# Turned queries and keys leave PSUM by kind: six wide copies in place of twelve narrow ones

**Trace summary.** The page is one execution under the profiler, slowest core; times in us unless marked ns, Lnnn a source line. Parts: engine busy times, 40 slices in busy tenths (PEclk is TensorE's granted clock), DMA queues, the critical chain, the costliest instruction groups (busy, mean ns, idle before and its releaser), DMA issues.

```text
span 117.2 us, 2108 instructions; the slowest of 8 cores (115.9 to 117.2 us)
## 1 busy us (share of the span) xinstructions
PE 103.4 (88%) x746; PEld 84.9 (72%) x746; DVE 84.6 (72%) x239; ACT 59.2 (50%) x131; POOL 33.4 (28%) x71
## 2 busy tenths in 40 slices
PE   6997998698989898989989969989876999899991
PEld 4766877676667567979979847859766798678870
DVE  5733658796877978899999996357997951474761
ACT  5051017947626432499978884715078175113800
POOL 7500677000000000089996772006303600000000
PEclk9999999999999999999999999999999999999998
DMA  3999999800000000000000000000000000000001
GB/s 76 115 276 268 335 307 318 305 19 0 0 6 0 0 0 0 0 3 0 8 0 0 0 0 0 6 0 3 0 0 0 0 6 0 0 0 6 0 0 45
DMA packets 1420, 6.16 MB, mean 53 GB/s; under 512 B 305, under 2 KB 770, under 8 KB 1154
## 3 DMA queue, kind: packets, MB, share of 16 engines
q1 hardware_dynamic: 1266, 5.90, 17.9%
q10 hardware_dynamic: 144, 0.13, 0.4%
HBM read 5.90 MB, written 0.13 MB: 51 GB/s over the span
## 4 chain that ended last, share of the span: by engine, by line
PE 48%; DVE 35%; ACT 8%; issue 6%; POOL 1%; DVEq 0%; ACTq 0%
PE bank L615 8%; DVE z_s L1061 6%; PE bank L354 4%; PE bank L450 3%; DVE negmax L943 3%; PE bank L477 3%; PE bank L673 3%; DVE Kp L938 3%; PE bank L608 2%; DVE stats L971 2%; PE bank L715 2%; PE bank L560 2%; DVE Qs L935 1%; PE bank L442 1%; ACT ET L783 1%
## 5 line engine op out<-in xcount | busy, mean ns | idle before, releaser
L354 PE MATMUL bank<-drive_in 128*128 128x256 bf16 x192 | 26.5, 282 | 1.1 <-DVE drive_in L876 1.1
L330 POOL TENSOR_TENSOR h_s<-ET 128x256 f32<-128x256 f32 x25 | 17.6, 729 | 33.4 <-ACT ET L837 33.4
L837 ACT ACTIVATE ET<-z_s,l2w 128x512 f32<-128x512 f32 x32 | 20.3, 710 | 3.6 <-DVE z_s L1061 3.6
L354 PEld LDWEIGHTS bank<-drive_in 128*128 128x128 bf16 x192 | 19.0, 101 | 4.1 <-DVE drive_in L876 1.1
L615 PE MATMUL bank<-h_s,W 128*128 128x256 f32 x64 | 17.6, 386 | 1.8 <-DVE h_s L1049 1.4
L1061 DVE TENSOR_TENSOR z_s<-bank,PB 128x1024 f32<-128x1024 f32 (+1 forms) x17 | 18.6, 1150 | 0.0
L615 PEld LDWEIGHTS bank<-h_s,W 128*128 128x128 f32 x64 | 10.5, 189 | 3.6 <-DVE h_s L1049 2.5
L608 PE MATMUL bank<-XN_C,W_hi 128*128 128x256 f32 x32 | 12.6, 394 | 0.0
L943 DVE TENSOR_REDUCE negmax<-bank 128x2 f32<-128x512 f32 (+1 forms) x16 | 8.5, 585 | 1.9 <-PE bank L419 1.2
L610 PE MATMUL bank<-XN_lo,W_hi 128*128 128x256 f32 x32 | 8.9, 283 | 0.0
L608 PE MATMUL bank<-XN_C,W_lo 128*128 128x256 f32 x32 | 8.9, 278 | 0.0
(11 more groups left out here) (252 smaller groups left out, 200.3 us busy)
## 6 DMA issues: line engine op xcount, KB each, us to landing
W<-in_W SPq DMA_DIRECT2D x2, 2048.0 KB, 15.2
exw<-in_exw SPq DMA_DIRECT2D x1, 836.0 KB, 19.2
l3w<-in_l3w SPq DMA_DIRECT2D x1, 304.0 KB, 5.0
l1w<-in_l1w SPq DMA_DIRECT2D x1, 256.5 KB, 4.8
xs<-in_x ACTq DMA_DIRECT2D x1, 128.0 KB, 2.5
out<-out_s SPq DMA_DIRECT2D x1, 128.0 KB, 1.7
wd<-in_wd SPq DMA_DIRECT2D x1, 64.5 KB, 2.7
Sdown<-in_Sdown SPq DMA_DIRECT2D x1, 32.0 KB, 20.6
```

The costliest lines, as they stand in the source:

```text
L330: nc.gpsimd.tensor_tensor(h_s[:, f % H_RING, :], g_s[:, f % G_RING, 0, :], g_s[:, f % G_RING, 1, :], ALU.add).then_inc(s_hp, 1)
L354: nc.tensor.matmul(bank[b][:, 0:N], drive_in[:, 0:P], drive_in[:, :], start=True, stop=True)
L837: nc.scalar.activation(g_s[:, f % G_RING, :, :], z_s[:, f // 2 % Z_RING, f % 2, :, :], ACT.Gelu, bias=b1[:, f:f + 1]).then_inc(s_g, 1)
```

**Timings so far.**

| what | value |
|---|---|
| time, median of 3 runs | 118.99 us (118.65 to 119.2) |
| time of the profiled execution | 118.97 us |
| its span on the slowest core (core 4) | 117.2 us; the others 115.9 to 116.7 |
| busy: TensorE / VectorE / ScalarE / GpSimd | 103.4 / 84.6 / 59.2 / 33.4 us |
| chain that ended last | TensorE 48%, VectorE 35%, ScalarE 8%, issue 6% |
| `Kp` copies on the chain (L938) / `Qs` copies (L935) | 3% / 1% |
| granted TensorE clock, mean of the cores | 0.996 to 1.0 |

**Task.**

```python
x = conv_attention(x)                       # L0: one head, softmax over 256 keys
x = x + attention8(group_norm(x))           # L1: 8 heads of 16, all 256 keys
t = tokens(x)
t = t + self_attention(layer_norm(t))       # L2
t = t + ffn(layer_norm(t))                  # L2: 8 experts x 512, top-2 weights
t = t + windowed_attention(layer_norm(t))   # L3: 8 heads of 16, RMS norm, rope, window 32
t = t + moe(layer_norm(t))                  # L3: 8 experts x 64, top-2

# inside L1 and L3, for each head:
logits = q @ k.T / sqrt(16)                 # L3: only keys i-31 .. i
out = softmax(logits) @ v
```

**Modification.** The transposes of a tile `t` go first through the queries of all eight heads, into one bank, and then through the keys of all eight, into the next. Before, each bank held queries and keys of four heads. A copy out of PSUM now takes 512 columns. VectorE makes the two `Qs` copies (one per tile) and the last `Kp` copy (tile 1, upper 64 partitions); ScalarE makes the other three `Kp` copies. In tile 1 both engines read bank 6, each its own 64 partitions. TensorE waits for the copies of both engines ahead of the first score; before, it waited for VectorE's there, and for ScalarE's ahead of the first transposed score (`scoresT`). The wait for the kept values moves to the keys of tile 1.

```diff
@@ -488,17 +488,15 @@
                     drive(f"l{L}_prep", 7)
 
                     for t in range(NT):
-                        if t == 1:
-                            pe.wait_ge(s_v[L], 1)
-                        for g in range(2):
-                            for kind in range(2):
-                                pe.wait_ge(s_hi[L], 2 * t + kind + 1)
-                                pe.wait_ge(s_lo[L], 2 * t + kind + 1)
-                                for b in range(2):
-                                    first = HPB * (2 * g + b)
-                                    ins = nc.tensor.transpose(bank[3 + 2 * t + g][:, T(2 * kind + b)],
-                                                              qk_T[:, t, kind, first:first + HPB, :, :].rearrange("p h r d -> p (h r d)"),
-                                                              ident[:, :])
+                        for kind in range(2):
+                            if t == 1 and kind == 1:
+                                pe.wait_ge(s_v[L], 1)
+                            pe.wait_ge(s_hi[L], 2 * t + kind + 1)
+                            pe.wait_ge(s_lo[L], 2 * t + kind + 1)
+                            for b in range(BLOCKS):
+                                ins = nc.tensor.transpose(bank[3 + 2 * t + kind][:, T(b)],
+                                                          qk_T[:, t, kind, HPB * b:HPB * (b + 1), :, :].rearrange("p h r d -> p (h r d)"),
+                                                          ident[:, :])
                             ins.then_inc(s_qkT[L], 1)
                     drive(f"l{L}_after_qkt", 7)
                     if L == 3:
@@ -507,10 +505,10 @@
                     pe.wait_ge(s_picks, len(picks) + 1)
                     if L == 1:
                         pe.wait_ge(s_kzero, 2)
-                    pe.wait_ge(s_QKv[L], 3 * NT)
+                    pe.wait_ge(s_QKv[L], 3)
+                    pe.wait_ge(s_QKa[L], 3)
                     for u in range(0, 3):
                         scores(u)
-                    pe.wait_ge(s_QKa[L], 3 * NT)
                     for u in range(0, 3):
                         scoresT(u)
                     scores(3)
@@ -763,13 +761,10 @@
                             nc.scalar.copy(to.bitcast(F32R), x[:, kind, :, None, :].broadcast_to([P, HEADS, 2, HD])).then_inc(s_hi[L], 1)
                     if L == 1:
                         keep_v(L)
-                    for t in range(NT):
+                    for t, i in ((0, 0), (0, 1), (1, 0)):
                         act.wait_ge(s_qkT[L], 2 * t + 2)
-                        qk = bank[4 + 2 * t][:, :].rearrange("p (c b n) -> p c b n", c=2, b=2)
-                        nc.scalar.copy(Qs[:, 2:4, T(t)], qk[:, 0, :, :]).then_inc(s_QKa[L], 1)
-                        for i in range(HPB):
-                            half = slice(i * SLOT, (i + 1) * SLOT)
-                            nc.scalar.copy(Kp[half, 4 + i:8:2, T(t)], qk[half, 1, :, :]).then_inc(s_QKa[L], 1)
+                        half = slice(i * SLOT, (i + 1) * SLOT)
+                        nc.scalar.copy(Kp[half, i:HEADS:2, T(t)], bank[4 + 2 * t][half, :].rearrange("p (b n) -> p b n", b=BLOCKS)).then_inc(s_QKa[L], 1)
                     meanwhile()
                     width = 2 * (KEYS if windowed else N)
 
@@ -931,11 +926,9 @@
                                                     ALU.subtract).then_inc(s_lo[L], 1)
                     for t in range(NT):
                         dve.wait_ge(s_qkT[L], 2 * t + 1)
-                        qk = bank[3 + 2 * t][:, :].rearrange("p (c b n) -> p c b n", c=2, b=2)
-                        nc.vector.tensor_copy(Qs[:, 0:2, T(t)], qk[:, 0, :, :]).then_inc(s_QKv[L], 1)
-                        for i in range(HPB):
-                            half = slice(i * SLOT, (i + 1) * SLOT)
-                            nc.vector.tensor_copy(Kp[half, i:4:2, T(t)], qk[half, 1, :, :]).then_inc(s_QKv[L], 1)
+                        nc.vector.tensor_copy(Qs[:, :, T(t)], bank[3 + 2 * t][:, :].rearrange("p (b n) -> p b n", b=BLOCKS)).then_inc(s_QKv[L], 1)
+                    dve.wait_ge(s_qkT[L], 2 * NT)
+                    nc.vector.tensor_copy(Kp[SLOT:P, 1:HEADS:2, T(1)], bank[6][SLOT:P, :].rearrange("p (b n) -> p b n", b=BLOCKS)).then_inc(s_QKv[L], 1)
                     width = 2 * (KEYS if windowed else N)
                     for g, us in enumerate(MAX_GROUPS):
                         for u in us:
```

More of the change, by code:

```diff
@@ L195, in build @@
          s_oT, s_oTs, s_y) = ({L: sem(f"l{L}_{n}") for L in (1, 3)} for n in (
-            "qk_projected", "v", "v_kept", "hi", "lo", "qkT", "QK_low_heads", "QK_high_heads", "scores", "negmax", "shift_split", "shiftT", "shift_kept",
+            "qk_projected", "v", "v_kept", "hi", "lo", "qkT", "QK_kept_vector", "QK_kept_act", "scores", "negmax", "shift_split", "shiftT", "shift_kept",
             "scoresT", "exp", "PV", "o_low_kept", "o_high_kept", "o_turned", "o_scaled", "oT", "oT_kept", "y"))
```

**Outcome.** The kernel needs nearly the same time, 0.4% less.

The changed kernel takes 118.40 us (median of 7 runs, 118.38 to 118.72), the kernel before 118.94 us (median of 7, 118.65 to 119.2). The ratio is 0.996, with a 95% interval of 0.9943 to 0.9978: 0.54 us by the medians.

What follows compares the result with a forecast made beforehand. Copies out of PSUM were taken to bound this stage. Ending them earlier should gain about 0.15 us in layer 1 and 0.18 to 0.3 in layer 3, together 0.33 to 0.45, giving 118.6 us, range 118.2 to 119.05.

Steps and rivals of the forecast that it cites:

- Copies: Layer 1: three 512-column copies, 0.69 us each on VectorE and 0.59 on ScalarE, end at 21.31 and 21.28, not 21.45 us.
- The same 0.14 us of lag: TensorE's first score follows the last copy by 0.14 us as before; layer 1 scores start about 0.15 us earlier.
- Layer 3: ScalarE's copies end by 88.81 us, TensorE starts at 88.99 instead of 89.13; gain 0.18 us, or up to 0.3.
- Nothing else on the chain changes: Outside the copy stages of layers 1 and 3 the chain stays as it was; the whole gain is 0.33 to 0.45 us.
- The rival, that two engines reading one bank hold each other up: Bank 6: last copies run serially, each layer loses about 0.69 us, about 120.0 us; slower by over 0.5% had chance 0.10.

**Why the prediction came out near, and which steps failed.**

The forecast was 118.6 us, most likely within 0.5% of before, in a range of 118.2 to 119.05. Measured were 118.40 us after 118.94, a ratio of 0.996 (0.9943 to 0.9978). The time lies in the range, but most of the 0.54 us came from a place that the forecast didn't name, so that it lies there is in good part luck.

**The main cause.** The change takes three instructions from ScalarE's stream ahead of the feed-forward stage of L2. In that stage VectorE makes the gated products (`z_s`), ScalarE takes their GELU, and GpSimd sums the two halves (`h_s`), 25 of 32 times; VectorE makes the other seven sums. With three instructions fewer the first GELU starts 0.79 us after the first gated product and no longer 1.11 us after it. GpSimd's sums then stand some 0.05 us earlier against VectorE's (the one under way had started 0.02 to 0.05 us ahead of VectorE's first sum, under 0.03 us on seven of the eight cores; now 0.05 to 0.08 us), and VectorE's first sum, which on three of eight cores waited out one more GpSimd sum (1.68 to 1.70 us in place of 1.00), no longer does. That is 0.68 us on the cores that it hits (26.45 us for the whole stage in place of 25.77), and the slowest core is the metric. Cores with the late GELU and a short sum need 25.77 us too, so the late GELU costs nothing else. That the place in ScalarE's stream does it is shown by crossing the two parts. The narrow copies, with only three copies of one column added on ScalarE, took 118.53 us where the kernel before took 118.97; the wide copies, with the same three added, took 118.85 us, against 118.40 without them. So the place is worth 0.44 to 0.45 us with either kind of copy. Over all cores profiled at the full clock, those with the GELU at 1.09 to 1.12 us had the long sum 6 times in 28, and those with it at 0.79 us 0 times in 24. At a clock of 0.90 it stood on 1 core of 4 with the late GELU (narrow copies) and on 2 of 8 with the early one (wide copies), so it is no fixed property of the copies. That the phase of the two engines decides it is likely, but not shown: with the late GELU the long sums at the full clock began 0.015 to 0.042 us behind a GpSimd sum, and short ones anywhere from 0.008 to 0.075 us behind.

The Trainium skill, "SBUF — State Buffer", section "SBUF: two separate sides", has VectorE and GpSimd take one pair of ports as an exclusive lock, held for a whole instruction, when a VectorE instruction has two inputs in SBUF and the GpSimd instruction reads SBUF. The traces agree with a wait of that kind: the same sum takes 0.42 us once GpSimd is done and 0.93 to 1.01 us beside it. The long case, 1.65 to 1.70 us, is one GpSimd sum (0.73 us) more.

Where the 0.33 us lies can be read from the traces. With 59 traced ScalarE instructions ahead of it (its waits included) the GELU was late in every profile, and with 56 and with 62 it was on time. When late, it starts 0.37 to 0.39 us behind ScalarE's own wait for the first product, and otherwise 0.06 us behind it. A DMA packet of 8 KB, of the kind `instruction`, moves with it. On all 32 profiled cores with the late GELU it starts 0.63 to 0.92 us after the GELU's start. With 56 instructions ahead it comes 1.04 to 1.38 us after it, and with 62 it comes 17 us before it. The row of its queue, in the kernel before on core 4 from 50.0 to 51.2 us (packets, MB, share of the DMA engines' time):

```profile
q14 instruction: 1, 0.01, 1.6%
```

So the delay goes together with the loading of instructions. That a block of ScalarE's instructions ends between its wait and this GELU would fit the late cases. It is not shown: the row names no engine, and three instructions more would not be expected to move such an end by 17 us. The Trainium skill, "Runtime: NRT & Kernel Launch", section "Instruction fetch mechanics", says that engines stream their instructions in blocks and that crossing a block is mostly hidden. If this is such a crossing, 0.33 us of it shows here.

**Copies: right.** Three passes of 512 columns were put at 0.69 us each on VectorE and 0.59 us on ScalarE. They took 0.69 and 0.58 us. VectorE's last was to end at 21.31 us on a core that starts these copies at 19.01 us; it ended at 21.29 us on a core that starts them at 19.00 us.

**"The same 0.14 us of lag": failed.** The forecast carried the old lag from the last copy to the first score into the new kernel. It became 0.25 us (in layer 1 on three cores even 0.43 us), so layer 1 gained 0.04 us on five cores and lost 0.13 on three, in place of the 0.15 us forecast. Putting the wait that ends last at the end took 0.07 us of the lag away. The other 0.04 us comes from there being two wait instructions: the second stands at least 0.106 us behind the first, and ScalarE's copies end only 0.07 us before VectorE's. The 0.18 us more on three cores also lies between the two waits (0.284 us in place of 0.106); why stays open.

**Layer 3: half.** The scores and the first maximum were to start 0.18 to 0.3 us sooner; 0.13 us came, as 0.11 us went into the same lag. Then 0.08 us of it was lost again. ScalarE is done with its copies sooner, so GpSimd's subtractions on the experts' weights start sooner, at 0.24 us ahead of the first maximum where they started 0.12 us behind it; one of the two small VectorE instructions behind the first maxima, which split the shifts, still waits for them (0.97 us for six columns), and the other is now slowed too (0.39 us). With the subtractions held back both took 0.17 us.

**"Nothing else on the chain changes": failed,** in both directions: by the 0.08 us in layer 3, and by the feed-forward stage. What the copies themselves give is 0.04 + 0.13 - 0.08 = 0.09 us on five cores, and a loss of 0.08 us on the other three. The forecast of 0.39 us was four times that, and the unforeseen part made up for it by luck.

**The rival, that two engines reading one bank hold each other up: not seen.** ScalarE's three copies took 578 to 582 ns, whether VectorE read the other half of the bank or another bank, and VectorE's key copy of 64 partitions 695 ns beside 681 to 692 for the query copies.

**What to carry to other kernels.**

When a gain is larger than the rows at the changed place allow, compare the stages of all cores before the story is believed: the place that moved may be far from the edit. A control with as many instructions as before, or with a few idle ones more, tells the effect of an edit from the effect of its place in the stream. And where VectorE and GpSimd both work on SBUF, a shift of 0.02 to 0.05 us between them went with the gain or loss of a whole GpSimd instruction, so a time measured on one such timing isn't a property of the code that was edited.

**What the runs showed of the hardware.**

- A VectorE sum with both inputs in SBUF that meets back-to-back GpSimd sums sometimes waits for one and sometimes for two: 0.93 to 1.01 us or 1.65 to 1.70 us for the same 256 columns.
- Six columns cast on VectorE from SBUF to SBUF took 0.97 us beside a GpSimd subtraction of 512 columns, 0.17 us without it.
- Halving the number of copies of a bank saved 0.14 us per pair on VectorE (two of 256 columns at 0.416 us against one at 0.695) and 0.15 us on ScalarE (two at 0.366 against one at 0.580), by the durations of the copies. Narrow copies overlap a little in the trace, so VectorE's stream gained less: six took 2.44 us, and three wide ones back to back would take about 2.1 us, an estimate from the 0.72 us between the starts of two.
- The order in which TensorE waits for two engines was worth 0.07 us at the first product behind them: the wait that ends last belongs last. A second wait instruction came 0.106 us behind the first (0.284 us on three cores of eight), even when it had nothing left to wait for.
- ScalarE's first GELU started 0.37 to 0.39 us behind its wait in place of 0.06 us when 59 traced instructions stood ahead of it, and not with 56 or 62.
